# Two of the four diagonal units of a causal attention block share one score bank, one exponential and one run of value products

### Which function is being tuned?

```python
scores = jnp.einsum('bhtd,bhsd->bhts', q, k) * scale
causal = jnp.triu(jnp.full((Tn, Tn), neg, dtype=scores.dtype), k=1)
probs = jax.nn.softmax(scores + causal, axis=-1)
y = jnp.einsum('bhts,bhsd->bhtd', probs, v)
...
x = x + _L0_attn_ref(_layernorm(x, axis=-1), ...)
x = x + _L0_ffn_ref(_layernorm(x, axis=-1), ...)
x = x + _L1_attn_ref(_layernorm(x, axis=-1), ...)
x = x + _L1_ffn_ref(_layernorm(x, axis=-1), ...)
```

### What was edited?

At each diagonal the units were j, j+1, j+2, j+3 (512, 384, 256, 128 columns). Now they are j (512), j+2 (256), and one unit of two pieces: j+1 in columns 0 to 384 of the bank and j+3 in columns 384 to 512. A unit is now a list of pieces (key tile, first column in the bank, columns). The shared unit's scores and triangles are written piece by piece into the same bank, one exponential per half covers both, and its value products run one piece after the other. A group has 36 units instead of 40. The order on TensorE is laid down anew by the same simulation.

```diff
@@ -94,7 +94,20 @@
 
 def pass_b_units():
 
-    return [(b, j, TB - max(0, j - TPB * b) * P) for b in range(NB) for j in range(TPB * (b + 1))]
+    units = []
+    for b in range(NB):
+        j = TPB * b
+        units += [(b, ((i, 0, TB),), TB) for i in range(j + 1)]
+        units += [(b, ((j + 2, 0, 2 * P),), 2 * P), (b, ((j + 1, 0, 3 * P), (j + 3, 3 * P, P)), TB)]
+    return units
+
+
+def first_of(unit):
+    return unit[1][0][0] == 0
+
+
+def last_of(unit):
+    return unit[1][-1][0] == TPB * (unit[0] + 1) - 1
 
 
 STACK_DMAS = 6
@@ -148,16 +161,17 @@
         segments.append(("values", k))
     for seg in segments:
         k = seg[1]
-        b, j, w = UNITS[k % NU]
+        unit = UNITS[k % NU]
+        b, _, w = unit
         blk = k // NU * NB + b
         while True:
 
             if seg[0] == "scores":
                 ready = exp_end[k - 1, seg[2]] if k else 0.0
-                if j == 0:
+                if first_of(unit):
                     ready = max(ready, rows_at[blk]) if len(rows_at) > blk else None
             else:
-                ready = max(exp_end[k, 1], out_free if j == 0 else 0.0)
+                ready = max(exp_end[k, 1], out_free if first_of(unit) else 0.0)
             n = len(step_end)
             a = step_ready(n) if n < NSTEP else None
             if a is not None and (a <= pe or ready is None or a < ready):
@@ -185,7 +199,7 @@
         else:
             pe += 4 * w * 0.46
             pv_end.append(pe)
-            if j == TPB * (b + 1) - 1:
+            if last_of(unit):
                 dve = max(dve, pe + 150) + OUT_NS
                 out_free = dve - OUT_NS + 800
         order.append(seg)
@@ -206,9 +220,8 @@
                 order.append(waiting)
                 waiting = None
             k = event[1]
-            b, j, _ = UNITS[k % NU]
-            if j == TPB * (b + 1) - 1:
-                waiting = ("output", k // NU * NB + b)
+            if last_of(UNITS[k % NU]):
+                waiting = ("output", k // NU * NB + UNITS[k % NU][0])
         elif event[0] == "step":
             order.append(event)
             if waiting is not None:
@@ -225,7 +238,7 @@
 
 ACC_ORDER = [("out", p) for p in range(NT // 2)] + [("down", p) for p in range(NT // 2)]
 EARLY_OUTS = NT // 2 - 2
-TAIL_UNIT = NG * NU - TPB * NB + 2
+TAIL_UNIT = NG * NU - sum(1 for u in UNITS if u[0] == NB - 1) + 2
 assert all(e[0] != "step" for e in SCHEDULE[SCHEDULE.index(("values", TAIL_UNIT)):])
 
 
@@ -836,32 +849,34 @@
 
             def scores(l, k, hh):
 
-                grp, (b, j, w) = k // NU, UNITS[k % NU]
-                if j == 0 and hh == 0:
+                grp, (b, pieces, _) = k // NU, UNITS[k % NU]
+                if first_of(UNITS[k % NU]) and hh == 0:
                     pe.wait_ge(a_row[l][b % 2], 48 * (grp * 2 + b // 2 + 1))
                 if k:
                     pe.wait_ge(at_exp[l], 2 * (k - 1) + hh + 1)
                 for h in (2 * hh, 2 * hh + 1):
-                    diag = j >= TPB * b
-                    last = pe.matmul(psum[:, h, 0:w], k_stack[0:KB[l], grp % 2, j // TPB, h, j % TPB * P:(j % TPB + 1) * P],
-                                     q_stack[0:KB[l], grp % 2, b, h, TB - w:TB],
-                                     start=True, stop=not diag)
-                    if diag:
-                        last = pe.matmul(psum[:, h, 0:P], tri[:, :], ident_bf[:, :], start=False, stop=True)
+                    for j, at, w in pieces:
+                        diag = j >= TPB * b
+                        last = pe.matmul(psum[:, h, at:at + w], k_stack[0:KB[l], grp % 2, j // TPB, h, j % TPB * P:(j % TPB + 1) * P],
+                                         q_stack[0:KB[l], grp % 2, b, h, TB - w:TB],
+                                         start=True, stop=not diag)
+                        if diag:
+                            last = pe.matmul(psum[:, h, at:at + P], tri[:, :], ident_bf[:, :], start=False, stop=True)
                 last.then_inc(at_score[l], 1)
 
             def values(l, k):
 
-                grp, (b, j, w) = k // NU, UNITS[k % NU]
+                grp, (b, pieces, _) = k // NU, UNITS[k % NU]
                 blk = grp * NB + b
-                if j == 0:
+                if first_of(UNITS[k % NU]):
                     if blk:
                         pe.wait_ge(at_ofree[l], blk)
                 pe.wait_ge(at_exp[l], 2 * k + 2)
-                for h in range(G):
-                    last = pe.matmul(psum[32 * h:32 * h + HD + 1, O_BANK, TB - w:TB], v_all[:, j, G * grp + h, :],
-                                     probs[:, (2 * k + h // 2) % 4, h % 2, 0:w], start=(j == 0), stop=(j == TPB * (b + 1) - 1),
-                                     skip_group_check=True)
+                for j, at, w in pieces:
+                    for h in range(G):
+                        last = pe.matmul(psum[32 * h:32 * h + HD + 1, O_BANK, TB - w:TB], v_all[:, j, G * grp + h, :],
+                                         probs[:, (2 * k + h // 2) % 4, h % 2, at:at + w], start=(j == 0), stop=(j == TPB * (b + 1) - 1),
+                                         skip_group_check=True)
                 last.then_inc(at_pv[l], 1)
 
             def out_pair(l, pair):
```

### What did one profiled run look like?

The page is one execution under the profiler, slowest core; times in us unless marked ns, Lnnn a source line. Parts: engine busy times, 40 slices in busy tenths (PEclk is TensorE's granted clock), DMA queues, the critical chain, the costliest instruction groups (busy, mean ns, idle before and its releaser), DMA issues.

```text
span 1404.1 us, 20003 instructions
## 1 busy us (share of the span) xinstructions
PE 1338.7 (95%) x7768; PEld 602.9 (43%) x7768; DVE 1019.4 (73%) x2093; ACT 664.0 (47%) x826; POOL 218.8 (16%) x362
## 2 busy tenths in 40 slices
PE   6899999999999999999999999999999999999998
PEld 4433334333333344656465333433333333465565
DVE  5699889898889624445358998998898892386655
ACT  3334465666666663121324355566566667522121
POOL 3411411211111100000123105102102201100000
PEclk9989899999999999999999999999999999999999
DMA  6551026005000000100226210450060000100000
GB/s 180 147 129 27 1 51 121 5 5 91 13 5 9 5 4 5 42 1 1 68 76 146 66 28 5 99 92 6 15 101 6 1 12 5 35 1 15 15 16 16
DMA packets 39705, 58.53 MB, mean 42 GB/s; under 512 B 11848, under 2 KB 30536, under 8 KB 39368
## 3 DMA queue, kind: packets, MB, share of 16 engines
q1 hardware_dynamic: 35002, 52.66, 16.5%
q0 software_dynamic: 4608, 4.60, 1.3%
HBM read 37.96 MB, written 14.68 MB: 37 GB/s over the span
## 4 chain that ended last, share of the span: by engine, by line
PE 84%; DVE 12%; issue 1%; ACT 1%; POOL 1%; DMA 1%; DVEq 0%; POOLq 0%
PE psum L862 19%; PE psum L830 17%; PE psum L846 16%; PE psum L950 9%; PE psum L930 6%; DVE mx L1099 6%; PE psum L938 3%; PE psum L788 3%; PE psum L881 2%; PE psum L850 2%; PE psum L796 2%; PE psum L834 2%; DVE area L1116 1%; PE psum L894 1%; DVE work L1248 1%
## 5 line engine op out<-in xcount | busy, mean ns | idle before, releaser
L1099 DVE TENSOR_REDUCE mx<-psum 128x1 f32<-128x512 f32 (+3 forms) x1120 | 680.0, 667 | 58.0 <-PE psum L830 32.7
L700 ACT ACTIVATE work<-psum 128x1024 f32<-128x1024 f32 (+3 forms) x640 | 541.8, 893 | 379.2 <-PE psum L846 239.1
L830 PE MATMUL psum<-k_stack,q_stack 108*128 108x512 bf16 (+7 forms) x1280 | 389.8, 360 | 14.7 <-DVE mx L1099 13.4
L846 PE MATMUL psum<-q_stack,k_stack 99*128 99x512 bf16 (+7 forms) x1280 | 347.9, 353 | 1.7 <-ACT work L700 1.3
L862 PE MATMUL psum<-work,v_all 128*17 128x512 f32 (+3 forms) x2560 | 297.4, 537 | 6.8 <-DVE area L1116 6.1
L830 PEld LDWEIGHTS psum<-k_stack,q_stack 96*128 96x128 bf16 (+1 forms) x1280 | 115.3, 99 | 296.8 <-DVE mx L1099 235.9
L846 PEld LDWEIGHTS psum<-q_stack,k_stack 99*128 99x128 bf16 (+1 forms) x1280 | 118.4, 99 | 147.1 <-ACT work L700 60.3
L950 PE MATMUL psum<-w_mix,work 128*128 128x256 f32 x512 | 122.2, 403 | 1.8 <-DVE work L1248 1.8
L950 PEld LDWEIGHTS psum<-w_mix,work 128*128 128x128 f32 x512 | 103.4, 203 | 18.2 <-DVE work L1248 2.4
L834 PE MATMUL psum<-tri,ident_bf 128*128 128x128 bf16 x512 | 102.0, 225 | 0.0
L850 PE MATMUL psum<-ident_bf,tri 128*128 128x128 bf16 x512 | 99.1, 219 | 0.0
(11 more groups left out here) (109 smaller groups left out, 926.8 us busy)
## 6 DMA issues: line engine op xcount, KB each, us to landing
q_parts<-work SPq DMA_DIRECT2D x32, 192.0 KB, 2.7
k_parts<-work SPq DMA_DIRECT2D x32, 192.0 KB, 3.1
xT<-area POOLq DMA_DIRECT2D x32, 128.0 KB, 2.5
q_stack<-q_parts SPq DMA_DIRECT2D x16, 192.0 KB, 3.2
k_stack<-k_parts SPq DMA_DIRECT2D x16, 192.0 KB, 3.7
q_stack<-q_parts SPq DMA_DIRECT2D x4, 768.0 KB, 9.4
k_stack<-k_parts SPq DMA_DIRECT2D x4, 768.0 KB, 18.2
xs<-x SPq DMA_DIRECT2D x4, 512.0 KB, 7.7
```

Source lines behind the costliest of these rows:

```text
L700: act.activation(probs[:, (2 * k + hh) % 4, :, 0:w], psum[:, 2 * hh:2 * hh + 2, 0:w], ACT.Exp).then_inc(at_exp[l], 1)
L830: last = pe.matmul(dst, q_stack[0:KA[l], par, i // TPB, h0 + h, i % TPB * P:(i % TPB + 1) * P], k_stack[0:KA[l], par, s0 // TB, h0 + h, s0 ...
L846: last = pe.matmul(psum[:, h, 0:w], k_stack[0:KB[l], grp % 2, j // TPB, h, j % TPB * P:(j % TPB + 1) * P], q_stack[0:KB[l], grp % 2, b, h, ...
L1099: V.tensor_reduce(mx[:, h0:h0 + nh, i, s0 // TB], slot[:, 0:nh * w].rearrange("p (h c) -> p h c", h=nh), AX.X, ALU.max).then_inc(a_max[l], 1)
```

### What were the times without the change?

| what | value |
|---|---|
| time, median of 3 runs | 1402.87 us (1398.38 to 1407.25) |
| the profiled execution | 1405.89 us, its span 1404.1 us, mean granted TensorE clock 0.972 |
| busy, share of the span | TensorE 95%, VectorE 73%, ScalarE 47%, GpSimd 16% |
| chain that ended last | TensorE 84%, VectorE 12%, all else 4% |
| value products (L862) | 297.4 us busy, 2560 records (two for each f32 product) |
| scores of the second pass (L846) | 347.9 us busy, 1280 products |
| triangle products of the second pass (L850) | 99.1 us busy, 512 products |
| exponentials (L700) | 541.8 us busy, 640 calls; the 128x1024 one takes 1021 ns |
| row maxima (L1099) | 680.0 us busy, 1120 calls |

### What did the forecast say?

TensorE was taken to set the pace in the attention. Some 7.0 us from saved run costs and 0.5 us per layer from exponentials made about 8 us, less 1 us for VectorE waits: 1396 us, 1388 to 1405 8 times in 10.

### What happened to the run time?

The edit hardly moved the run time (-0.38%).

The kernel now takes 1397.69 us (median of 20 runs, 1394.81 to 1403.11) against 1405.35 us before (median of 20 runs, 1398.28 to 1410.96): the ratio is 0.9962, 95% interval 0.9949 to 0.9976, so about 5 us less (0.0038 x 1405 = 5.3 us, by the interval 3.4 to 7.2). The two medians alone are 7.7 us apart, a little more than the interval allows.

The account below looks back on a forecast made before the run.

Parts of the forecast that it names:

- The fixed cost of a run: TensorE, value products: 0.13 us behind each run plus 0.09 us ahead; 32 shared runs save 7.0 us, nearly all on the path.
- Waits on VectorE, taken as 1 us more: TensorE in attention: longer waits on VectorE's maxima, which come no sooner, take 1 us off the gain.
- The exponential has room, so it counts only at each layer's end: ScalarE loses some 11 us of calls; this counts only in each layer's last block, perhaps 0.5 us per layer.
- The feared wait on the wide exponential: Shared exponential follows the short 256-wide unit, max steps fail to cover it: TensorE waits 0.5 us per block, 16 us, 1412 us.

### Why was the prediction right, and where its sum was wrong?

**The main cause.** The kernel ran about 5 us faster (ratio 0.9962, interval 0.9949 to 0.9976; 1397.69 us, where 1396 were forecast, 7 us below the kernel before, with 1388 to 1405 as the range). Most of it came because TensorE, which sets the pace in the attention, goes 32 times less often from bf16 score products into a run of f32 value products and back. With only that undone, the two pieces' value products separated by one other entry of TensorE's order and all else as in the change, the kernel took 1401.82 us, ratio 0.9998 (0.9983 to 1.0014) to the kernel before. At the same granted clock, 0.972, it took 1402.2 us on average (nine executions), against 1398.0 with the change (nine) and 1404.7 before (three). So about 4 of the 6 to 7 us are the shared run's; the other 2 to 3 came with the shared bank, the shared exponential and the order laid down for them, which no run takes apart further.

**The fixed cost of a run: right in size, too high in what reaches the time.** The prediction read 0.13 us behind each run and 0.09 us ahead of it off the trace, 7.0 us in 32 blocks. The shared run took 0.990 us where 384 and 128 columns by themselves took 0.772 + 0.346 = 1.118: 0.128 us saved behind, and one gap of 0.096 us saved ahead. The two pieces do follow each other without a gap. But the prediction put nearly all of it on the path: with the pieces separated in 30 blocks, 30 x 0.22 = 6.7 us, about 4 us came back at the same granted clock.

Where the cost comes from, the trace of the kernel before narrows down. The Trainium skill, "TensorEngine Tiling (Array Packing)", Key Properties, says that a change of tiling mode drains TensorE. The trace agrees so far: the cost stands where products of 128 output rows and products of 17 rows at four places of the bank meet. The change of type, bf16 to f32, is not the cause. A full-size f32 product of the projections starts 0.215 us behind a 512-column bf16 one, which is no gap, and a bf16 product starts 0.428 us behind a full-size f32 record of 512 columns, just as the next such record does. And from a value run's last record to a full-size f32 product, with no change of type, it is 0.523 us, as it is to a bf16 product (0.525).

**Waits on VectorE, taken as 1 us more: mis-sized, and in two directions.** Counted from start to start beyond what the columns take at the full clock, TensorE lost 5.7 us more than before ahead of max steps, their triangle products and the transposes of the finished maxima (54.0 against 48.3 us, both attentions). More than half of that, 3.2 us, stands ahead of the transposes alone. Against that, 6.1 us of waits of the value products on VectorE's read of the output bank vanished, which the prediction had not counted at all. Together with the 3.1 us of saved gaps, and less the 1.6 us of new waits on the last exponentials, that is 7.6 of the 8.9 us by which the time ahead of value runs fell. The two changes of waiting nearly cancel, and that the sum came out near although this term was wrong is luck. They came without the shared run: with its pieces separated, 53.3 us already stood ahead of max steps and the bank wait was down to 0.6 us. The order of the units alone does not do it, as with the four units merely reordered the bank wait was still 5.3 us.

**The exponential has room, so it counts only at each layer's end: too simple.** At the end it did bring little: from the last transpose of finished maxima to the end of the last value product a layer took 51.7 us before and 50.8 to 51.0 after, with 0.8 us given back where the last run waits for the wide exponential. But the change also reorders the units, and the order alone cost time: the kernel before with its four diagonal units merely in the order 512, 256, 384, 128 took 1407.90 us, ratio 1.0042. With the shared bank and exponential added, and the order laid down for them, it came back to 0.9998. At the same granted clock these were 1404.7 us before, 1407.0 reordered and 1402.2 with bank and exponential. The prediction counted the order as free and the shared exponential as worth 1 us; here the one cost 2 to 3 us and the other gave back about 5.

**The feared wait on the wide exponential.** The prediction's way to a slower time was a wait of 0.5 us per block, 16 us. In the change TensorE's listed waits on exponentials are 1.6 us ahead of value products, all in the two last runs, and 0.2 us ahead of score products. The danger was real for another form of the same idea: with the four units and exponentials kept and only the 256- and 128-wide value runs joined, score products waited 25.5 us for exponentials and the kernel took 1430.67 us, ratio 1.0206; with the joined run moved forward between the next unit's score halves it still took 1413.26 us, ratio 1.0081. Its run was 0.127 us shorter than the two it replaced all the same. The likely reason is that with one shared exponential both pieces become ready at once, which no run tested by itself.

**What stays open.** Why the new order alone makes the kernel slower is not known. In its trace 3.4 us more stand ahead of score products, but its attentions are only 3.2 us longer than before, about what its 6.8 us more at the lower clock cost at half the speed. The order does move work: from the last transpose of finished maxima to the end a layer took 55.8 us against 51.7, and the part before was shorter by as much once the lower clock is set aside. Whether the change itself moves the granted clock is not shown either: executions of the kernel before had 0.969 to 0.976 and those of the change 0.969 to 0.975.

### What carries over to other kernels?

Where TensorE sets the pace, measure a kind of run at two widths: what is left at width zero is the price of switching, and joining two runs saves it once. Join runs whose inputs become ready together; holding one back for the other holds its buffers, and the engine that fills them, which here made the kernel 2% slower. When a change also reorders the work, count the order as a term of its own, since here it alone cost 0.2 to 0.4%. And when two traces differ by a few us, look first at how long each stood at the lower clock.

### What did the runs show of the hardware?

- TensorE pays 0.22 us for each turn from bf16 score products into f32 value products of 17 output rows and back: 0.096 us ahead (the median in every kernel here) and 0.13 us behind, whatever the width from 128 to 512 columns (0.346, 0.559, 0.772 and 0.985 us for 128, 256, 384 and 512, 0.213 for each 128). At full clock a 512-column bf16 product costs 0.22 us, so each turn costs as much as one more product. Turns between bf16 and full-size f32 products cost nothing that shows (0.215 us behind a 512-column bf16 product, 0.428 behind a 512-column f32 record).
- The profile counts TensorE as busy through these turns. It is busy 49.17 of 50 us in the middle of the attention, and yet the starts show some 150 us of the 914 us of both attentions (45.6 + 40.4 + 16.2 + 48.3) beyond what the columns take at the full clock; a part of that is waits, and about 22 us, half of 44.4, are stretches at the lower clock. A product's modelled end, 0.38 us after its start where the next one starts after 0.22, covers gaps shorter than the difference.
